# A rebuilt first part, and a lead of 8 units instead of 9, in a feed-forward, attention, feed-forward kernel

### What does this kernel compute?

```python
def ternary(w):                       # weights to -1, 0, 1
    scale = maximum(mean(abs(w)), 1e-8)
    return clip(round(w / scale), -1, 1)

def ffn(x, W1, b1, W2, b2):           # 128 -> 512 -> 128
    h = gelu(x @ ternary(W1).T + b1)  # exact gelu
    return h @ ternary(W2).T + b2

def attn(x, wq, bq, wk, bk, wv, bv, wo, bo):   # 16 heads of 8
    q, k, v = (heads(x @ w.T + b) for w, b in ((wq, bq), (wk, bk), (wv, bv)))
    a = softmax(q @ k.T / sqrt(16))
    return merge(a @ v) @ wo.T + bo

x = x + 0.5 * ffn(layernorm(x))       # x: (16, 512, 128) float32
x = x + attn(layernorm(x))
x = x + 0.5 * ffn(layernorm(x))
```

### What does the change do?

The first group's rows of q and k are now projected directly, with weights that hold each column four times, in pieces (128 columns of q, halves of k), and split with a per-partition scale; the selection matrix and the picks go. A and B both get their low parts by GpSimd from a whole copy. The warm matmuls in the ramp go, and the projections of A and B are spread over units 0 to 8. The first norms use other forms of the VectorE instructions, the residual of A is taken in halves, the weights are loaded from the other DMA queue, and the constants in two loads. DMA loads of the rows are issued five for each maximum. LEAD goes from 9 to 8, TURN from 6 to 5.

```diff
-TURN = 6
+TURN = 5
-LEAD = 9
-NORMALISED = 5
+LEAD = 8
+CENTRED = 4
-WARM_UP, RAMP, TAIL = (6, 4), (4, 1, 1, 1, 1, 1, 1, 2, 2, 2, 2, 2, 2, 2), 4
+WARM_UP, TAIL = (14, 2), 4
...
 # ScalarE, in order, between the gelus and the exponentials
+            def high_rows(which, hh, cols, ps, count, bank, is_low, bias, signal):
+                e.wait_ge(ps, count)
+                e.activation(rows_high[:, which, hh, cols], bank[:, cols], ACT.Identity, bias=bias[:, hh:hh + 1],
+                             scale=is_low).then_inc(signal, 1)
...
+            high_rows(1, 0, EARLY, q_rows_ps, 1, st_bank[2], is_low_q, bq_low, q_rows_high)
+            for n in range(2):
+                high_rows(0, 0, HALF[n], k_rows_ps, n + 1, s_pair[1][:, n, :], is_low_k, bk_low, k_rows_high)
+            high_rows(1, 0, LATE, q_rows_ps, 2, st_bank[0], is_low_q, bq_low, q_rows_high)
+            parts_high(A, att[A].q_ps, q_parts, bq_c, att[A].q_hi, st_bank[1])
+            whole_out(A, 0, st_bank[1])
+            high_rows(0, 1, ALL, k_rows_ps, 3, st_bank[2], is_low_k, bk_low, k_rows_high)
+            high_rows(1, 1, ALL, q_rows_ps, 3, st_bank[0], is_low_q, bq_low, q_rows_high)
+            e.activation(q_rows_whole[:, :], st_bank[0][:, :], ACT.Identity, bias=bq_rows[:, 1:2]).then_inc(q_rows_full, 1)
+            parts_high(A, att[A].k_ps, k_parts, bk_c, att[A].k_hi, shared)
+            whole_out(A, 1, shared)
+            centred_by_scale(B, att, centre_ready[1])
+            whole_out(A, 2, st_bank[1])
+            x_turned(B, [shared])
+            table_of(ACT.Exp)
+            parts_high(B, att[B].q_ps, q_parts, bq_c, att[B].q_hi, st_bank[2])
+            whole_out(B, 0, st_bank[2])
...
                     if what[1] == 0:
-                        table_of(ACT.Exp)
+                        parts_high(B, att[B].k_ps, k_parts, bk_c, att[B].k_hi, st_bank[1])
+                        whole_out(B, 1, st_bank[1])
+                        whole_out(B, 2, shared)
...
 # VectorE
+            def rows_out(which, hh, cols, high, count, bank, bias, rows, signal):
+                e.wait_ge(high, count)
+                e.scalar_tensor_tensor(rows[:, 0, hh, cols], bank[:, cols], bias[:, hh:hh + 1], rows_high[:, which, hh, cols],
+                                       ALU.add, ALU.subtract).then_inc(signal, 1)
...
 # TensorE, after the first feed-forward part
-            keep_warm(2, s_pair[1][:, 1, :])
             e.wait_ge(att[A].xt, 1)
+            project_columns(A, wq_rows[0], st_bank[2], EARLY).then_inc(q_rows_ps, 1)
+            project_columns(A, wk_rows[0], s_pair[1][:, 0, :], HALF[0]).then_inc(k_rows_ps, 1)
+            e.wait_ge(att[A].xt, 2)
+            project_columns(A, wk_rows[0], s_pair[1][:, 1, :], HALF[1]).then_inc(k_rows_ps, 1)
+            project_columns(A, wq_rows[0], st_bank[0], LATE).then_inc(q_rows_ps, 1)
             project(A, wq_s, st_bank[1], att[A].q_ps)
-            project(A, wk_s, st_bank[0], att[A].k_ps)
-            project_v(A, shared)
...
-            e.wait_ge(first[B].h_ready, FT)
-            keep_warm(4, s_pair[1][:, 1, :])
-            e.wait_ge(select_ready, 1)
-            pick_q(0)
-            pick_k(0)
-            keep_warm(RAMP[0], s_pair[0][:, 0, :])
...
                 if n >= 2:
                     e.wait_ge(s_used, n - 1)
-                if 0 < u < len(RAMP):
-                    keep_warm(RAMP[u], score_bank(n)[:, 0, :])
...
-            shifted_pair(UNITS - 9)
             shifted(UNITS - 8, 0)
-            weighted(GROUPS - 2, 1)
+            weighted(GROUPS - 2, 1, 1, 2)
```

More of the change, by code:

```diff
@@ L67, in build, with in_halves, in_one @@
         shared = ctx.enter_context(nc.psum_tensor("shared", [P, L], F32))
+        def in_halves(first, second):
+            return [first[:, 0:P], first[:, P:2 * P], second[:, 0:P], second[:, P:2 * P]]
+        def in_one(bank):
+            return [bank[:, j * P:(j + 1) * P] for j in range(T)]
         def h_bank(f):
@@ L98, in build @@
         w1_raw, w2_raw, w_abs = h[:, B, 0, :], h[:, B, 1, :], h[:, B, 2:4, :]
-        whole = h[:, A, 0:3, :]
+        q_rows_whole = h[:, A, 0, :]
+        whole = [h[:, b, 1:4, :] for b in range(NB)]
         x_t = sb("x_t", [P, NB, L])
@@ L242, in _ @@
             load_rows(1, 0, 2 * TERMS)
-            load_rows(2, 0, 2 * TERMS)
             for v in range(GROUPS * PAIRS):
                 load_max(v)
[L246 to L252, removed]
+                for n in range(LOADS * v, LOADS * (v + 1)):
+                    g, of_group = divmod(n + 2 * 2 * TERMS, 2 * TERMS)
+                    if g < GROUPS:
+                        if g == NG and of_group == 0:
+                            load_fill(B, slice(NG, GROUPS))
+                        load_rows(g, of_group, of_group + 1)
             for b in range(NB):
-                e.wait_ge(second[b].done, 1)
+                e.wait_ge(second[b].done, T)
                 e.dma_start(out[b].rearrange("(p j) d -> p j d", j=T), res[:, b, :, :]).then_inc(stored, 16)
@@ L287, in clear_rows, with add_to_v, low_of_whole @@
                     i.then_inc(rows_clear[b], 1)
+            def add_to_v(b):
+                e.wait_ge(v_set[b], 3)
+                e.wait_ge(whole_done[b], 3)
+                e.tensor_tensor(v_aug[:, b, :, :, 0:DH], whole[b][:, 2, :].rearrange("p (j h d) -> p j h d", j=T, d=DH),
+                                bv_r.rearrange("p (h d) -> p h d", d=DH).unsqueeze(1).broadcast_to([P, T, HEADS, DH]),
+                                ALU.add).then_inc(att[b].v, 1)
+            def low_of_whole(b, n, parts, signal):
+                e.wait_ge(whole_done[b], n + 1)
+                e.tensor_tensor(parts[:, b, 1, :], whole[b][:, n, :], parts[:, b, 0, :], ALU.subtract).then_inc(signal, 1)
             clear_rows(A, k_rows, slice(1, NG))
-            clear_rows(A, q_rows, slice(1, NG))
+            clear_v(A, 0)
             inverse_std(A, first)
-            set_v(A)
-            cols = slice(0, FT * D // 2)
+            inverse_std(B, first)
+            cols = slice(FT * D // 2, FT * D)
             e.wait_ge(halves, 2)
@@ L366, in centred_by_scale, with x_turned, parts_high, whole_out @@
                                      scale=rstd[:, b, j:j + 1])
[L367 to L377, removed]
+                    i.then_inc(norm[b].step, 1)
+            def x_turned(b, bank, pieces=1):
+                for n in range(pieces):
+                    cols = slice(n * L // pieces, (n + 1) * L // pieces)
+                    e.wait_ge(att[b].turned, (n + 1) * T // pieces)
+                    e.activation(x_t[:, b, cols], bank[n][:, 0:L // pieces], ACT.Copy).then_inc(att[b].xt, 2 // pieces)
+            def high_rows(which, hh, cols, ps, count, bank, is_low, bias, signal):
+                e.wait_ge(ps, count)
+                e.activation(rows_high[:, which, hh, cols], bank[:, cols], ACT.Identity, bias=bias[:, hh:hh + 1],
+                             scale=is_low).then_inc(signal, 1)
+            def parts_high(b, ps, parts, bias, signal, bank):
+                e.wait_ge(ps, 1)
+                e.activation(parts[:, b, 0, :], bank[:, :], ACT.Identity, bias=bias).then_inc(signal, 1)
+            def whole_out(b, n, bank):
+                bias = (bq_c, bk_c, None)[n]
+                if bias is None:
+                    e.wait_ge(att[b].v_ps, 1)
+                    e.activation(whole[b][:, n, :], bank[:, :], ACT.Copy).then_inc(whole_done[b], 1)
+                else:
+                    e.activation(whole[b][:, n, :], bank[:, :], ACT.Identity, bias=bias).then_inc(whole_done[b], 1)
             def table_of(function):
@@ L403, in _ @@
[L403 to L415, removed]
@@ L417, in _ @@
-            x_turned(B, shared)
-            for n in range(3):
-                whole_out(n)
+            e.wait_ge(small_in, 16)
+            centred_by_scale(B, first, centre_ready[0])
+            gelu(A, first, range(2))
+            high(B, first, st_bank[1])
+            gelu(A, first, range(2, FT))
+            gelu(B, first)
+            x_turned(A, st_bank[0:2], 2)
+            e.wait_ge(const_in, 16)
+            high_rows(1, 0, EARLY, q_rows_ps, 1, st_bank[2], is_low_q, bq_low, q_rows_high)
@@ L520, in _ @@
+                e.scalar_tensor_tensor(half_down[:, n:n + 1], st_bank[1 + n][:, 0:1], -0.5 / (D * F), least[:, 1:2],
+                                       ALU.mult, ALU.min).then_inc(halves, 1)
+            e.wait_ge(set_up, 2)
             statistics(A, first, x_in[A], 16)
+            statistics(B, first, x_in[B], 16)
+            centred(A, first)
             thresholds(0)
+            centre_of(B, first, centre_ready[0])
             e.wait_ge(halves, 1)
             e.tensor_scalar(w_abs[:, 0, :], w1_raw[:, :], half_down[:, 0:1], None, ALU.is_lt).then_inc(w_step, 1)
-            centred(A, first)
@@ L637, in hidden, with hidden_in_turn, ffn_out @@
                 hidden_low(b, ffn)
-            def ffn_out(b, ffn, bank, blocks=range(FT)):
```

(109 more changed lines are left out.)

277 lines of the change are left out of this document (145 added, 132 removed).

### What does the profiler show before the change?

One profiled execution on the slowest core, in us unless ns is written; L12 is line 12 of the kernel. 1 busy time (PEld: TensorE's weight loads), 2 busy tenths in 40 slices (PEclk: granted clock), 3 DMA queues, 4 the chain that ended last, 5 costly groups with the idle time before them and its releaser, 6 DMA issues.

```text
span 159.3 us, 2969 instructions; the slowest of 8 cores (158.6 to 159.3 us)
## 1 busy us (share of the span) xinstructions
PE 145.8 (92%) x1058; PEld 79.4 (50%) x1058; DVE 112.6 (71%) x181; ACT 102.5 (64%) x197; POOL 44.7 (28%) x70
## 2 busy tenths in 40 slices
PE   5378998999899999999999999999999999979791
PEld 5265988754344434344443444444444434269681
DVE  0397674857688899999989889799899515645601
ACT  3111573355556889978978888789789788733160
POOL 8786896756003421000000000000000002302300
PEclk9999999999999999999999999999999999999999
DMA  3920000044102213122122112000000000000011
GB/s 93 265 66 0 0 0 6 14 101 101 47 21 64 50 35 89 37 71 52 33 57 68 34 38 70 2 6 0 2 2 4 2 2 0 2 4 2 0 66 66
DMA packets 4311, 6.27 MB, mean 39 GB/s; under 512 B 1096, under 2 KB 1576, under 8 KB 4296
## 3 DMA queue, kind: packets, MB, share of 16 engines
q1 hardware_dynamic: 4008, 5.56, 13.7%
q10 hardware_dynamic: 288, 0.52, 1.1%
HBM read 1.64 MB, written 0.52 MB: 14 GB/s over the span
## 4 chain that ended last, share of the span: by engine, by line
PE 79%; DVE 8%; DMA 3%; ACT 3%; issue 2%; POOL 2%; ACTq 0%
PE shared L796 22%; PE st_bank L777 17%; PE s_pair L746 10%; PE st_bank L644 5%; PE s_pair L660 5%; DMA res<-in_x 3%; DVE xn L482 3%; PE s_pair L806 3%; PE s_pair L627 2%; POOL rstd L276 2%; PE s_pair L632 2%; PE st_bank L766 2%; DVE stats L469 2%; PE shared L618 1%; PE shared L650 1%
## 5 line engine op out<-in xcount | busy, mean ns | idle before, releaser
L564 DVE TENSOR_REDUCE row_max<-s_pair 128x2 f32<-128x1024 f32 x64 | 77.3, 1226 | 10.9 <-PE s_pair L746 10.0
L427 ACT ACTIVATE probs<-st_bank 128x512 f32<-128x512 f32 x122 | 66.0, 593 | 15.1 <-PE st_bank L777 13.0
L796 PE MATMUL shared<-probs,v_aug 128*32 128x256 f32 (+1 forms) x456 | 39.4, 417 | 0.5 <-ACT m_turned L435 0.2
L777 PE MATMUL st_bank<-q_rows,k_rows 64*128 64x512 f32 x122 | 34.8, 482 | 0.0
L746 PE MATMUL s_pair<-k_rows,q_rows 64*128 64x512 f32 x128 | 31.6, 432 | 0.0
L321 POOL CAST m_stage<-row_max 128x8 fp32r<-128x8 f32 x16 | 3.0, 189 | 76.0 <-DVE row_max L564 76.0
L777 PEld LDWEIGHTS st_bank<-q_rows,k_rows 64*128 64x128 f32 x122 | 14.3, 183 | 19.0 <-ACT probs L427 11.8
L796 PEld LDWEIGHTS shared<-probs,v_aug 128*32 128x32 f32 x456 | 9.2, 107 | 18.8 <-ACT probs L427 10.1
L746 PEld LDWEIGHTS s_pair<-k_rows,q_rows 64*128 64x128 f32 x128 | 13.6, 185 | 5.6 <-issue 5.0
L644 PE MATMUL st_bank<-w_t,h 128*128 128x128 f32 x128 | 15.9, 279 | 0.2
L644 PEld LDWEIGHTS st_bank<-w_t,h 128*128 128x128 f32 x128 | 15.2, 195 | 1.5 <-ACT h L359 1.0
(11 more groups left out here) (110 smaller groups left out, 140.4 us busy)
## 6 DMA issues: line engine op xcount, KB each, us to landing
q_rows<-q_parts SPq DMA_DIRECT2D x28, 64.0 KB, 2.0
k_rows<-k_parts SPq DMA_DIRECT2D x28, 64.0 KB, 2.0
res<-in_x SPq DMA_DIRECT2D x2, 256.0 KB, 6.4
h<-in_w ACTq DMA_DIRECT2D x2, 256.0 KB, 6.7
out<-res SPq DMA_DIRECT2D x2, 256.0 KB, 2.1
const<-in_consts SPq DMA_DIRECT2D x1, 451.5 KB, 8.6
q_rows<-m_turned SPq DMA_DIRECT2D x16, 8.0 KB
probs<-in_select SPq DMA_DIRECT2D x1, 128.0 KB, 8.4
```

The costliest lines, as they stand in the source:

```text
L427: e.activation(probs[:, v % PROB_SLOTS, kt, s, :], ring_bank(n)[:, :], ACT.Exp, scale=SCALE)\
L564: e.tensor_reduce(row_max[:, v % 2, :, t], score_bank(n)[:, :, :], AX.X, ALU.max).then_inc(s_used, 1)
L777: e.matmul(ring_bank(n)[:, :], k_rows[rows, g, hh, kt * P:(kt + 1) * P], q_rows[rows, g, hh, :], start=True, stop=True).then_inc(bank_fill ...
L796: i = e.matmul(shared[VW * n:VW * n + VW, cols], v_aug[:, b, kt, GROUP * c + n, :], probs[:, slot, kt, s, cols], start=(kt == 0 and half = ...
```

### How fast was the old version?

| what | before |
|---|---|
| median time | 161.15 us (161.14 to 161.43, 3 runs) |
| the profiled execution | 161.12 us, span 159.3 us on the slowest core |
| TensorE matmul | 145.8 us busy, 92% |
| VectorE | 112.6 us, 71% |
| ScalarE | 102.5 us, 64% |
| GpSimd | 44.7 us, 28% |
| granted TensorE clock | 1.0 in all stretches |
| chain that ended last, by engine | TensorE 79%, VectorE 8%, DMA 3%, ScalarE 3% |

### What did the forecast say?

The prediction took TensorE to bound the kernel, through the path to the first scores and then the full stretch of units. It summed 161.15 - 7 + 0.3 + 1.4 to about 155.8 us, range 153.3 to 158.8.

### Did it help?

Faster: a run takes 2.8% less time than it did.

The kernel takes 156.56 us (156.35 to 156.80, 4 runs) against 161.14 us before (160.80 to 161.43, 4 runs): a ratio of 0.972, 95% interval 0.969 to 0.974. It is 4.6 us faster, and the time lies inside the forecast range.

The account below looks back on a forecast made before the run.

Parts of the forecast that it names:

- The first score near 30 us: Before the scores: with direct projection of q and k, the first score matmul comes near 30 us, some 4.7 us earlier.
- the detour over split, pick and copy: Between projections (28.77 us) and first score (34.58): q and k's indirect way, to be replaced by direct projection in pieces.
- The ramp, with the weighted sums near 49 us: First score to first weighted sum: five units of 1.25 us, weighted sums near 49 instead of 56.03, 7 us gained.
- 1.7 us given back behind the first weighted sum: From the first weighted sum on: 0.3 us for one more score pair plus 1.4 us for waits at turns.
- one additional score pair in the full stretch: Full stretch of TensorE: one unit less of lead puts one more score pair there, costing 0.3 us.
- waits at the early turns: Some 14 turns of the maxima, a unit earlier: 0.1 to 0.15 us each, 1.5 to 2 in all; 1.4 summed.
- The clock, held in reserve for the slower side: Thin first units: without warm matmuls the clock falls and early turns wait, about 162.5 us; chance of slower 0.05.

### Why the prediction held, and which of its steps did not

**The main cause.** The kernel is 4.6 us faster because the rebuilt first part brings the first score from 34.5 to 25.0 us. With that part and the old lead of 9 units and turn ahead of unit 6 the kernel takes 150.44 us, 11.0 us under the kernel before: about 9 us at the first score (34.5 and 25.7 us on the slowest cores), and 1.9 between it and the first weighted sum. The shorter lead and the earlier turn take 6.1 us of it back, and 156.56 us is left.

**The first score near 30 us: too small a gain.** The forecast left the feed-forward stretch where it was, as its matmuls stay, and took only the detour over split, pick and copy out (4.7 us). The detour did shrink, from 5.9 us (28.6 to 34.5) to 3.0 (21.6 to 24.6, on a core whose clock held), but the stretch ahead of it came 7 us earlier as well. The hidden layer of A began at 9.5 instead of 13.3 us, and from there to the projections it took 12.0 instead of 15.3 us.

Of these 3.3 us, 1.6 lie in the hidden matmuls themselves, as the eight of them took 3.6 us before and 2.0 after. Four of them took 2.05 us in the kernel before, on every core, and 1.18 in the kernel after; at a granted clock of 0.50 (1.2 GHz) they took 2.08 us in the run with the weights' loads put back on ScalarE's queue. So the kernel before ran there at the lower level: two of its cores show 0.50 from 10 to 14 us, and the slowest one shows 1.00 with the same durations, so its row of 1.0 throughout does not settle it. TensorE had been idle just before, for 1.1 us on that core; in the kernel after useless matmuls and the transposing kept it busy up to 0.5 us ahead of them. No run takes these matmuls or the idle time away alone, so what moved the clock there is read from the traces. Of the rest, VectorE starts on the residual, now in two halves, 0.9 us sooner after the hidden matmuls, and the projections follow the norm 0.8 us sooner.

For the earlier start of the hidden layer several changes come together, and no run takes them apart in full. x came at 4.1 instead of 6.3 us on the cores compared, because of the queue that loads the weights: with their loads put back it came at 4.4 to 6.3 us. But other cores of the kernel before had x at 4.2 us and began the first transposing only 0.7 us sooner (10.7 against 11.4), as GpSimd's clearing ran until 7.1 us ahead of the inverse root. The new forms of the VectorE operations are not what moved it: with the old ones the hidden layer began at 9.5 to 10.1 us too. They matter at the attention norm, where the kernel with lead 9 and turn 6 and the old forms took 153.41 instead of 150.44 us. There the four centring operations took 3.30 us beside GpSimd's clearing against 1.14 us in the new form; in the kernel before the clearing had ended by then, and they took 1.11. The Trainium skill, page "SBUF — State Buffer", section "Who interferes with whom", says that tensor_scalar can enter a two-port mode, which takes a port pair that VectorE shares with GpSimd and holds it exclusively, while an operation with two SBUF inputs meets only GpSimd instructions that read. By that rule the trace agrees: the clearing only writes, and the form with two inputs ran in 1.14 us beside it.

**The ramp, with the weighted sums near 49 us: nearly right in sum, wrong in its parts.** They began at 47.4 us on the slowest core, but from the first score it took 22.4 us, more than the 21.5 of before, where the forecast had 19. Where the clock held it was 21.4 us. The useless matmuls were not what held the ramp. With a lead of 8 the first shifted matmul waited for the first maxima, which ScalarE copied out at 36.1 us, behind its own table load, and whose transfer ended at 38.0 us; with a lead of 9 it also began at 38.0, without a wait. So the unit less of lead gained no time at the start. TensorE waited 0.8 us for that transfer, 1.1 for the exponentials and 1.1 for the split ahead of the early turn, 3.0 us in all, and VectorE had 2.7 of 5 us of work from 37 to 42 us, against 5.0 with lead 9 and turn 6. There the ramp did speed up, to 19.6 us, one unit more included. The forecast counted a wait at the turns of the full stretch alone and put those of the ramp at nothing.

**1.7 us given back behind the first weighted sum: right where the clock held.** From the first weighted sum to the end the forecast expected 0.3 us more for one additional score pair in the full stretch, and 1.4 for waits at the early turns. In this part the two cores of the changed kernel that kept the clock take 105.3 us, and all eight take 103.4 to 103.6 with lead 9 and turn 6, 1.8 us less. Of it the early turn makes about 1.2: the time of a unit rises from 1.38 to 1.41 us, over 50 units, as three reductions, the split, the turn and the next score stand in a loop of 5.36 us for four units, against 5.20 without it. The forecast took 1.4 us for this in its sum, although its own step says 1.5 to 2 us in all. The additional unit makes the rest: 1.4 us in the full stretch, less 0.9 us of a shorter drain, where 0.3 was forecast.

**The clock, held in reserve for the slower side, was part of the likeliest case.** In the changed kernel the granted clock was half, 1.2 instead of 2.4 GHz, from 42 to 50 us on the slowest core, and most cores show it. In all four runs such cores span 152.8 to 155.0 us, those that kept it 151.1 to 152.0, and with lead 9 and turn 6 it is 147.3 to 149.0. As the slowest core is timed, about 2.4 of the 6.1 us are the clock's; against the kernel before, the part behind the first weighted sum is 2.0 us longer on the cores that kept it and 3.9 us on the slowest. With useless matmuls placed only inside waits, the clock held on most cores, these spanned 151.5 to 152.7 us, and the kernel took 155.44 us. The forecast blamed the missing warm matmuls. But with none of them and lead 9 and turn 6 the clock held on all eight cores in every run, where TensorE had 4.6 of 5 us of work ahead of the place, and not 3.0. So it is the waits of that stretch that open the way for the fall, but they do not decide it: one core with 3.3 of 5 us and the same three waits kept the clock in the same execution. What decides between such cores stays open. The Trainium skill, page "TensorE: Matmul & The Clock Gate", section "HAM oscillation — how this bites in real kernels", describes a matmul engine that falls back while it waits for data and begins the next stretch at the low clock. The trace agrees in part: waits of 0.8 to 1.1 us, one of them for the maxima's transfer, came before the fall, and it did not follow on every core.

**The total.** 155.8 us was forecast and 156.56 measured. The start gained 9.5 us instead of 4.7, which paid for a ramp that gained nothing (2.3 was forecast) and for a loss of 3.9 us behind it instead of 1.7. The nearness is in good part luck: a start that gained 4.8 us more than forecast makes up for a ramp and a loss behind it that are together 5.4 us worse.

**Lead or turn.** On the rebuilt first part the four combinations of lead and turn took: 9 and 6, 150.44 us; 9 and 5, 155.91; 8 and 6, 156.22; 8 and 5, 156.56. Either step alone costs 5.5 us or more, with the low clock in it, since in all but the first of the four more than half of the cores lost it. The maxima need a unit of slack for the split on one side of the turn and three units for the copy and the transfer on the other. With turn 6 and lead 8 TensorE's weight loads waited 6.2 us in 12 places for transfers, against 1.8 us in 2 places with turn 5 and lead 8.

**What stays open.** The parts of the rebuilt first part (direct projection, no useless matmuls in the ramp, more of them at the start, GpSimd's order, the halves) were not put back one by one, apart from the forms and the weights' queue. So the share of each in the 9.5 us is read from traces and not shown by a run.

### What carries over to other kernels?

When a software pipeline is shortened by one stage, list for each hand-over when its data is ready and when the next engine in its order asks for it, and do this for the ramp as well as for the full stretch: here the early turn's waits in the full stretch cost 1.2 us, much as priced, and three waits of 0.8 to 1.1 us in the ramp, priced at nothing, cost 1.8 us and opened the way for the low clock. Keep the slack where an in-order queue holds both a consumer that waits and the work that another engine needs next. On eight cores look at each core's clock, as one core that loses it sets the time (1.5 to 2.9 us here), and place useless matmuls only inside waits.

### What did the runs show that was not expected?

- Four centring operations of 128x128 float32 with two scalar operands on VectorE: 1.11 us with no clearing beside them, 3.30 us beside GpSimd's clearing, and 1.14 us beside it in the form with a broadcast second tensor.
- The low clock is drawn per core and per run: with the same program, cores spanned 151.1 to 155.0 us, by a mean clock of 1.0 down to 0.962.
- With the weights loaded from ScalarE's queue x was used from 4.4 to 6.3 us on, by core, and from 3.5 to 4.2 us with all loads on one queue. Where it came by 5.2 us the first score came at 25.2 to 26.1 us; where it came later, the clock fell in the stretch from 8 to 20 us and the first score came at 28.6 to 29.6 us.
- A clock row of 1.00 did not prove the full clock: in the kernel before, four matmuls of 512 columns took 2.05 us on cores that show 1.00 and 2.04 on cores that show 0.50 in the same stretch, and 1.18 us in the kernel after.
